# VectorE's second pass as one written-out sequence for four tiles, with mixes split and squares moved to ScalarE

**Trace summary.** The page is one execution under the profiler, slowest core; times in us unless marked ns, Lnnn a source line. Parts: engine busy times, 40 slices in busy tenths (PEclk is TensorE's granted clock), DMA queues, the critical chain, the costliest instruction groups (busy, mean ns, idle before and its releaser), DMA issues.

```text
span 1162.1 us, 24606 instructions; the slowest of 8 cores (1140.3 to 1162.1 us)
## 1 busy us (share of the span) xinstructions
PE 1045.8 (90%) x7696; PEld 590.7 (51%) x7696; DVE 887.7 (76%) x1721; ACT 645.5 (56%) x1044; POOL 163.4 (14%) x183
## 2 busy tenths in 40 slices
PE   2798999999999988798998898999999999899996
PEld 1244554545555544354555555555555555555553
DVE  2657586968769669688878878878878878888774
ACT  5366677777778554254454554545555555455551
POOL 2002022011120114002102102102102102102100
PEclk9799999999999999799999999999999999999998
DMA  8999789674642899542443543544553653644330
GB/s 174 174 183 205 186 152 225 124 174 164 127 149 53 207 168 267 150 137 96 151 137 115 170 154 110 182 165 134 186 192 133 186 191 120 182 165 154 120 119 37
DMA packets 83867, 180.53 MB, mean 155 GB/s; under 512 B 7840, under 2 KB 30368, under 8 KB 83744
## 3 DMA queue, kind: packets, MB, share of 16 engines
q1 hardware_dynamic: 57712, 105.49, 29.7%
q0 software_dynamic: 26032, 73.47, 28.3%
HBM read 134.84 MB, written 58.79 MB: 167 GB/s over the span
## 4 chain that ended last, share of the span: by engine, by line
PE 51%; DVE 19%; DMA 15%; issue 11%; ACT 3%; DVEq 1%; SPq 1%; POOL 0%; another core or an unknown queue 0%; ACTq 0%; POOLq 0%
PE PS L526 22%; PE PS L646 18%; DMA b_XS<-xn_sp 11%; DVE b_xr L925 4%; DMA a_wpk<-wqkv 3%; PE PS L590 3%; ACT b_e L782 2%; DVE b_x L1049 2%; PE PS L572 1%; DVE b_e L966 1%; DVE b_X L904 1%; DVE b_r L1039 1%; PE PS L567 1%; PE PS L490 1%; PE PS L481 1%
## 5 line engine op out<-in xcount | busy, mean ns | idle before, releaser
L782 ACT ACTIVATE b_e<-PS,s_con 128x512 bf16<-128x512 f32 (+1 forms) x368 | 219.5, 632 | 175.8 <-PE PS L572 156.7
L646 PE MATMUL PS<-s_wv,b_ka 128*128 128x512 bf16 x512 | 123.8, 386 | 25.1 <-DVE b_r L1039 19.9
L646 PE MATMUL PS<-b_xk,s_wk 128*128 128x512 bf16 x512 | 119.9, 379 | 15.0 <-DVE b_x L1049 13.1
L646 PE MATMUL PS<-b_wo,b_hf 128*128 128x512 bf16 x512 | 123.7, 386 | 10.3 <-DVE b_hf L1070 10.3
L526 PE MATMUL PS<-a_xf,a_wpk 128*128 128x512 bf16 x512 | 121.2, 391 | 6.4 <-DMA a_wpk<-wqkv 6.2
L526 PE MATMUL PS<-a_xf,a_wpv 128*128 128x512 bf16 x512 | 120.5, 391 | 5.4 <-DMA a_wpv<-wqkv 4.0
L646 PE MATMUL PS<-s_wr,b_xr 128*128 128x512 bf16 x512 | 121.9, 382 | 2.7 <-DVE b_x L1049 1.9
L882 DVE TENSOR_TENSOR a_cv<-a_cv,a_tmp 128x2048 bf16<-128x2048 bf16 x96 | 117.0, 1219 | 3.1 <-DVE a_cv L882 3.1
L526 PE MATMUL PS<-a_xf,a_wpq 128*128 128x512 bf16 x512 | 116.9, 379 | 0.0
L860 DVE TENSOR_SCALAR a_tmp<-a_vh,s_cw 128x512 bf16<-128x512 bf16 x384 | 109.2, 351 | 6.1
L470 POOL DMA_DIRECT2D y<-b_x x32 | 18.0, 562 | 561.7 <-DVE b_x L1049 515.0
(11 more groups left out here) (98 smaller groups left out, 1809.8 us busy)
## 6 DMA issues: line engine op xcount, KB each, us to landing
b_x<-x SPq DMA_DIRECT2D x32, 512.0 KB, 5.8
y<-b_x POOLq DMA_DIRECT2D x32, 512.0 KB, 3.0
b_vf<-v_sp SPq DMA_DIRECT2D x40, 258.0 KB, 4.9
a_x<-x SPq DMA_DIRECT2D x20, 512.0 KB, 10.7
b_kf<-k_sp SPq DMA_DIRECT2D x40, 256.0 KB, 4.0
v_sp<-a_vt POOLq DMA_DIRECT2D x8, 1032.0 KB, 7.2
b_vn<-v_sp SPq DMA_DIRECT2D x32, 258.0 KB, 3.6
xn_sp<-a_xf POOLq DMA_DIRECT2D x8, 1024.0 KB, 17.8
```

What stands on the lines that cost most here:

```text
L646: last = e.matmul(bank(n % 3), lhs, rhs, start=(kc == 0), stop=(kc == 7), skip_group_check=True)
L782: e.activation(dst, src, AF.Exp, bias=s_con[:, 0:1], scale=SCL).then_inc(SM["ac_e"], 1)
```

**Starting point.**

- median of 3 runs: 1176.61 us (1166.84 to 1177.75)
- profiled execution, its own time; span of its slowest core: 1163.63 us; 1162.1 us
- busy over the span: PE 90%, DVE 76%, ACT 56%, POOL 14%
- 900 to 1000 us, busy us of 100: PE 94.52, DVE 82.76, ACT 53.46, POOL 14.43; granted clock 1.00
- 600 to 700 us, busy us of 100: PE 90.33, DVE 82.09, ACT 50.44, POOL 11.13; granted clock 1.00
- tap product of the first pass, line 860, 128x512 bf16, tensor_scalar: 351 ns
- sum of the first pass, line 882, 128x2048 bf16: 1219 ns
- exp of q, line 788, 128x1024 bf16: 1060 ns

**Reference program.**

```python
xn = layernorm(x)
# attention on xn, with the residual of xn
q, k, v = split(xn @ Wqkv)
# keys at offsets 0, 1, 2, 4, ..., 4096 back
w = softmax(where(valid, q . k[pos - offset] / sqrt(d), -inf))
tele = sum(w * v[pos - offset])
conv = causal_depthwise_conv(v, conv_w, 7 taps)
fq, fk = elu(q) + 1, elu(k) + 1
low = (fq @ (fk^T v)) / (fq . sum(fk) + 1e-6)
attn = xn + (tele + conv + low) @ Wo
# mixed feed-forward on xn
xr = mu_r * xn + (1 - mu_r) * xn_prev
xk = mu_k * xn + (1 - mu_k) * xn_prev
ffn = sigmoid(xr @ W_r) * (square(relu(xk @ W_k)) @ W_v)
y = x + attn + ffn
```

**Modification.**

- GpSimd's squares of relu(k) become Square activations on ScalarE, after the relu and the exponentials of the same step.
- relu(q) is written by ScalarE into b_fq; VectorE only adds the clipped exponential to it.
- A mix is no longer one scalar_tensor_tensor of 128x512; it is a product (tensor_scalar, 128x512), and one addition for four heads (128x2048). The difference X - XS comes in four parts.
- VectorE's operations of the second pass are no longer placed by TensorE's steps but by a fixed list of 128 calls, `period`, that covers four tiles and is repeated; a call that falls outside the data does nothing. `low` and `t1` are cut into their single operations (add, reciprocal, product), which the list places apart.
- The loads of X and the dense blocks wait for the new counts. TensorE's order is unchanged.

```diff
-            e.wait_ge(SM["dv_xr"], st)
+            e.wait_ge(SM["dv_xr"], 2 * st)
...
-        def square(st, b):
-            e.wait_ge(SM["ac_k"], 8 * st + b + 1)
-            e.tensor_tensor(b_ka[:, b, :], b_ka[:, b, :], b_ka[:, b, :], ALU.mult).then_inc(SM["po_ka"], 1)
-
-        for b in range(8):
-            square(0, b)
         for g in range(NG):
             d = dense_at(g)
-            if d is None:
-                continue
-            if d[0] == "K":
-                square(d[1], d[2])
-            if d[0] == "W" and d[2] == 1:
+            if d is not None and d[0] == "W" and d[2] == 1:
...
-                    e.wait_ge(SM["dv_xk"], a + 1)
+                    e.wait_ge(SM["dv_xk"], 2 * a + 2)
...
-                    e.wait_ge(SM["po_ka"], 8 * (a // 4 + 1))
+                    e.wait_ge(SM["ac_ka"], 8 * (a // 4 + 1))
...
+        def square(st, b):
+            e.wait_ge(SM["ac_k"], 8 * st + b + 1)
+            e.activation(b_ka[:, b, :], b_ka[:, b, :], AF.Square).then_inc(SM["ac_ka"], 1)
+
         for b in range(8):
             relu_k(0, b)
+            if b > 0:
+                square(0, b - 1)
...
+            if r >= 2:
+                e.wait_ge(SM["pe_d"], RING[("L", r - 2, 2)] + 1)
+            e.activation(b_fq[:, r % 2, :, :], b_q[:, r % 4, :, :], AF.Relu).then_inc(SM["ac_fq"], 1)
 
         fq_exp(0)
+        square(0, 7)
...
+            if d is not None and d[0] == "K":
+                square(d[1], d[2])
...
+        def diff(st, q):
+            if not due("diff", st, q, NST):
+                return
+            if q == 0:
+                e.wait_ge(SM["d_X"], 32 * (st + 1))
+            mix_n[q] = own(e.tensor_tensor(b_X[:, 2 * q:2 * q + 2, :], b_X[:, 2 * q:2 * q + 2, :], b_XS[:, 2 * q:2 * q + 2, :],
+                                           ALU.subtract))
 
...
-            inst = e.scalar_tensor_tensor(b_xk[:, h, :], b_X[:, h, :], s_muk[:, h:h + 1], b_XS[:, h, :], ALU.mult, ALU.add)
-            if h == 7:
-                inst.then_inc(SM["dv_xk"], 1)
+            if h % 2 == 0:
+                after(mix_n[h // 2])
+            inst = e.tensor_scalar(b_xk[:, h, :], b_X[:, h, :], s_muk[:, h:h + 1], None, ALU.mult)
+            if h % 4 == 3:
+                inst.then_inc(SM["dv_mk"], 1)
+
+        def sum_k(st, q):
+            if not due("sum_k", st, q, NST):
+                return
+            e.wait_ge(SM["dv_mk"], 2 * st + q + 1)
+            e.tensor_tensor(b_xk[:, 4 * q:4 * q + 4, :], b_xk[:, 4 * q:4 * q + 4, :], b_XS[:, 4 * q:4 * q + 4, :],
+                            ALU.add).then_inc(SM["dv_xk"], 1)
 
...
-            inst = e.scalar_tensor_tensor(b_xr[:, h, :], b_X[:, h, :], s_mur[:, h:h + 1], b_XS[:, h, :], ALU.mult, ALU.add)
-            if h == 7:
-                inst.then_inc(SM["dv_xr"], 1)
-
-        mix_n, made, added = [0], [0], [0]
+            inst = e.tensor_scalar(b_xr[:, h, :], b_X[:, h, :], s_mur[:, h:h + 1], None, ALU.mult)
+            if h % 4 == 3:
+                inst.then_inc(SM["dv_mr"], 1)
+
+        def sum_r(st, q):
+            if not due("sum_r", st, q, NST):
+                return
+            e.wait_ge(SM["dv_mr"], 2 * st + q + 1)
+            e.tensor_tensor(b_xr[:, 4 * q:4 * q + 4, :], b_xr[:, 4 * q:4 * q + 4, :], b_XS[:, 4 * q:4 * q + 4, :],
+                            ALU.add).then_inc(SM["dv_xr"], 1)
+
...
+        def fq_min(r):
+            if not due("fq_min", r, 0, NT):
+                return
+            e.wait_ge(SM["ac_fq"], 2 * r + 1)
+            done["min", r] = own(e.tensor_scalar(b_eq[:], b_eq[:], 1.0, None, ALU.min))
+
+        def fq_sum(r):
+            if not due("fq_sum", r, 0, NT):
+                return
+            e.wait_ge(SM["ac_fq"], 2 * r + 2)
+            after(done["min", r])
+            e.tensor_tensor(b_fq[:, r % 2, :, :], b_fq[:, r % 2, :, :], b_eq[:], ALU.add).then_inc(SM["dv_fq"], 1)
+
...
+        def period(st):
+            r = 4 * st
+            h_out(r)
+            low_rcp(r + 1, 0)
+            masks(r + 1, 2)
+            low_mul(r + 1, 0)
+            diff(st + 1, 0)
+            v_out(r, 1)
+            y_sum(r)
+            low_add(r + 1, 1)
+            w_out(r, 0)
+            low_rcp(r + 1, 1)
+            low_mul(r + 1, 1)
+            mix_k(st + 1, 0)
+            w_out(r, 1)
+            diff(st + 1, 1)
+            rden(r + 1, 0)
+            fq_min(r + 2)
+            masks(r + 1, 3)
+            t1(r + 1, 0)
+            fq_sum(r + 2)
+            low_add(r + 1, 2)
+            masks(r + 2, 0)
+            low_rcp(r + 1, 2)
+            rden(r + 1, 1)
+            low_mul(r + 1, 2)
+            t1(r + 1, 1)
+            mix_k(st + 1, 1)
+            h_sum(r + 1)
+            mix_k(st + 1, 2)
+            v_out(r + 1, 0)
+            v_out(r + 1, 1)
+            y_sum(r + 1)
+            mix_k(st + 1, 3)
+            diff(st + 1, 2)
+            low_add(r + 2, 0)
+            h_out(r + 1)
...
+            mix_r(st + 1, 0)
+            low_rcp(r + 3, 0)
+            low_mul(r + 3, 0)
+            masks(r + 3, 2)
+            v_out(r + 3, 1)
+            mix_r(st + 1, 1)
+            mix_r(st + 1, 2)
+            y_sum(r + 3)
+            w_out(r + 2, 0)
+            low_add(r + 3, 1)
+            mix_r(st + 1, 3)
...
+            fq_sum(r + 5)
+            v_out(r + 4, 0)
+            low_add(r + 5, 0)
...
-        fq_out(0)
-        for g in range(NG):
-            st, p = g // 32, g % 32
-            d = dense_at(g)
...
-            if g % 8 == 7 and g // 8 + 1 < NT:
-                fq_out(g // 8 + 1)
-            if st + 1 < NST and p == 11:
-                mix_n[0] = mix_d(st + 1)
-            if st + 1 < NST and 12 <= p < 28 and p % 2 == 0:
-                mix_k(st + 1, (p - 12) // 2)
-            if st + 1 < NST and p >= 29:
-                mix_r(st + 1, p - 29)
-            if 1 <= st < NST and p < 5:
-                mix_r(st, 3 + p)
+        sum_r(0, 0)
+        sum_r(0, 1)
+        fq_min(0)
+        fq_sum(0)
+        for st in range(-2, NST + 2):
+            period(st)
```

More of the change, by code:

```diff
@@ L246, in build_nc @@
               "dv_m", "dv_t1", "dv_lo", "dv_h", "dv_ht", "dv_v", "dv_y1", "dv_w", "dv_fq", "dv_xk", "dv_xr",
-              "po_rstd", "po_halo", "po_ka"]
+              "dv_mk", "dv_mr", "po_rstd", "po_halo", "ac_ka"]
     SM = {n: stck.enter_context(nc.semaphore(n)) for n in names}
@@ L623, in dense @@
                 if a % 4 == 0:
-                    e.wait_ge(SM["dv_xr"], a // 4 + 1)
+                    e.wait_ge(SM["dv_xr"], 2 * (a // 4) + 2)
                 if a == 0:
@@ L819, in vector_prog, with due @@
     def vector_prog(e):
-        cnt = [0]
+        cnt, mix_n, done, seen = [0], [0] * 4, {}, set()
+        def due(what, i, j, n):
+            if not 0 <= i < n or (what, i, j) in seen:
+                return False
+            seen.add((what, i, j))
+            return True
         def own(inst):
@@ L900, in conv_done @@
             return 2 * st + 2 if st < NST - 1 else 2 * st + 1
-        def mix_d(st):
-            e.wait_ge(SM["d_X"], 32 * (st + 1))
-            return own(e.tensor_tensor(b_X[:], b_X[:], b_XS[:], ALU.subtract))
+        def diff(st, q):
[5 more added lines that the diff above has]
+                                           ALU.subtract))
         def mix_k(st, h):
+            if not due("mix_k", st, h, NST):
+                return
             if h == 0:
@@ L912, in mix_k @@
                     e.wait_ge(SM["pe_d"], RING[("K", st - 1, 7)] + 1)
-                after(mix_n[0])
-            inst = e.scalar_tensor_tensor(b_xk[:, h, :], b_X[:, h, :], s_muk[:, h:h + 1], b_XS[:, h, :], ALU.mult, ALU.add)
-            if h == 7:
-                inst.then_inc(SM["dv_xk"], 1)
+            if h % 2 == 0:
[9 more added lines that the diff above has]
+                            ALU.add).then_inc(SM["dv_xk"], 1)
         def mix_r(st, h):
+            if not due("mix_r", st, h, NST):
+                return
             if h == 0:
@@ L924, in mix_r @@
                     e.wait_ge(SM["pe_d"], RING[("R", 4 * st - 1, 1)] + 1)
-            inst = e.scalar_tensor_tensor(b_xr[:, h, :], b_X[:, h, :], s_mur[:, h:h + 1], b_XS[:, h, :], ALU.mult, ALU.add)
-            if h == 7:
-                inst.then_inc(SM["dv_xr"], 1)
-        mix_n, made, added = [0], [0], [0]
+            inst = e.tensor_scalar(b_xr[:, h, :], b_X[:, h, :], s_mur[:, h:h + 1], None, ALU.mult)
[7 more added lines that the diff above has]
+                            ALU.add).then_inc(SM["dv_xr"], 1)
+        made, added = [0], [0]
         e.memset(a_vt[:], 1.0).then_inc(SM["dv_init"], 1)
@@ L952, in vector_prog @@
                 e.wait_ge(SM["d_c"], 48)
-                mix_n[0] = mix_d(0)
+                for q in range(4):
+                    diff(0, q)
                 for h in range(H):
                     mix_k(0, h)
+                sum_k(0, 0)
+                sum_k(0, 1)
                 fk(st)
@@ L959, in vector_prog, with masks @@
             conv(st, 1, 0, 7)
```

(180 more changed lines are left out.)

**Outcome.** Faster: a run takes 4.9% less time than it did.

The changed kernel took 1112.55 us (median of 4 runs, 1110.51 the fastest) against 1171.72 us for the kernel before in the same comparison: a ratio of 0.951, 95% interval 0.946 to 0.956. The forecast was 1146 us, between 1122 and 1172 us, so the gain was 59 us where 30 were expected.

A forecast was written before the change was run, and what follows sets the result against it. The prediction took TensorE's waits for VectorE's results in the second pass, about 45 us, as nearly all there was to win. It expected two thirds back, 30 us, giving 1146 us, between 1122 and 1172 us.

The forecast's parts named there:

- VectorE's releases: Second pass: TensorE does nearly all the work; its longest waits on another engine are for VectorE's results, 25.7 us in 420 us.
- 45 us of such waits: Second pass: 25.7 us of TensorE's waits on VectorE, scaled to some 650 us and raised for lighter early tiles.
- VectorE's work would shrink by 9 to 10 us per four tiles: Second pass: squares leave GpSimd, mixes go from 13.0 to 10.5 us, fq sums save 2.2 us, of VectorE's 71 us.
- the squares' part: Second pass: masks took 1.79 us beside a GpSimd square, 0.96 without; eight squares cost VectorE up to 6.6 us per four tiles.
- this shorter work is what pays, with the order as an extra: Second pass: VectorE's work shortens by 9 to 10 us per four tiles; the order also puts sums TensorE awaits ahead of mixes.
- two thirds of the 45 us: Second pass: the share of TensorE's waits on VectorE expected back, 30 us, giving 1146 us.
- ScalarE has room: Second pass: ScalarE, busy 53%, takes about 9 us more per four tiles; single exponentials can come a microsecond later.
- The fear that the fixed order holds VectorE at operations whose inputs are not there: Second pass: with delayed exponentials, half a microsecond of new waits per tile over 32 tiles gives 1193 us; slower had chance 0.09.

**Why the prediction was right in direction and half the size.**

**Main cause.** The gain comes mostly from the order of VectorE's operations, not from their being fewer or shorter. With the new fixed order (which cuts the difference, low and t1 into parts) and all the old operations (mixes and fq in one operation each, squares on GpSimd) the kernel took 1122.18 us, a ratio of 0.960 (0.952 to 0.967), or 47 us by 0.040 times 1172 us. With all the new operations in the old order it took 1154.76 us, 0.986 (0.978 to 0.994), some 16 us. Both together give 0.951. What both shorten is TensorE's waits on VectorE. From the first store of y to the last, which mark the ends of the first and the last tile of 128 rows, they come to (median of the 8 cores of one execution each):

| kernel | first store at us | first to last store us | TensorE's waits on VectorE us | TensorE busy us |
|---|---|---|---|---|
| before | 488.0 | 662.3 | 48.7 | 605.6 |
| order alone | 479.9 | 629.1 | 24.4 | 600.8 |
| operations alone | 490.8 | 643.5 | 26.8 | 606.5 |
| both | 482.9 | 614.7 | 7.1 | 598.4 |

By these waits the two are nearly alike, 24.3 and 21.9 us. So the waits do not explain why the order brings three times as much of the kernel's time. What sets the two apart is an earlier first store, some 5 us less busy time of TensorE (why either moved stays open), and above all the slowest core, which sets the kernel's time. With the order alone the 8 cores need 628.9 to 634.3 us from first to last store; with the operations alone 631.7 to 654.4 us, because on some of them VectorE still stands at the difference X - XS until XS (the rows of xn_prev, loaded from HBM) has landed: 1.0 and 1.7 us on its two fastest cores, 11.8 and 16.3 us on its two slowest. Its cores 2 and 7 lie 22.1 us apart: 14.9 us of TensorE's waits on VectorE and 7.3 us of its busy time, at a mean granted clock of 1.00 and 0.98. At the median core the order brings 33 us between the stores and the operations 19.

**What the order does.** VectorE runs its program in order, and TensorE's next block needs the PSUM bank that a W sum or V product frees. The timeline of VectorE before shows a W sum behind work that nothing waits for so soon:

```profile
877.54 0.95 DVE L966 TENSOR_TENSOR b_e<-b_e,s_mask 128x1536 uint16<-128x1536 uint16 x1
...
879.41 0.41 DVE L1021 TENSOR_SCALAR b_eq<-b_eq 128x1024 bf16<-128x1024 bf16 x1
879.93 1.23 DVE L1025 SCALAR_TENSOR_TENSOR b_fq<-b_q,b_eq 128x1024 bf16<-128x1024 bf16 x1
881.08 0.75 DVE L925 SCALAR_TENSOR_TENSOR b_xr<-b_X,s_mur,b_XS 128x512 bf16<-128x512 bf16 x1
881.74 0.68 DVE L1049 TENSOR_TENSOR b_x<-b_x,PS 128x512 f32<-128x512 f32 x1
```

and TensorE's timeline what that costs, the W block that is summed and the K block that waits for its bank:

```profile
876.04 1.89 PE L646 MATMUL PS<-b_wo,b_hf 128*128 128x512 bf16 x8
...
882.57 1.67 PE L646 MATMUL PS<-b_xk,s_wk 128*128 128x512 bf16 x7 [1.44 <-DVE b_x L1049]
```

The block ended at 877.9 us and its sum began at 881.74 us, 3.8 us later. In the changed kernel, at the same place of the sequence, the block and the K block behind (its first four matmuls), and in VectorE's timeline the sum:

```profile
839.28 1.89 PE L636 MATMUL PS<-b_wo,b_hf 128*128 128x512 bf16 x8
...
844.20 1.03 PE L636 MATMUL PS<-b_xk,s_wk 128*128 128x512 bf16 x4
```

```profile
842.00 0.68 DVE L1132 TENSOR_TENSOR b_x<-b_x,PS 128x512 f32<-128x512 f32 x1
...
842.70 0.39 DVE L1102 TENSOR_SCALAR b_eq<-b_eq 128x1024 bf16<-128x1024 bf16 x1
```

The sum begins 0.8 us after the block's end (841.17 us), before the work for fq, and the K block waits for nothing.

**The second piece of the order** is the place of the difference X - XS, which waits for a load. In the kernel before it stood ahead of the V product. On core 2:

```profile
819.27 2.29 DVE L904 TENSOR_TENSOR b_X<-b_X,b_XS 128x4096 bf16<-128x4096 bf16 x1 [2.92 <-DMA b_XS<-xn_sp]
821.66 0.75 DVE L914 SCALAR_TENSOR_TENSOR b_xk<-b_X,s_muk,b_XS 128x512 bf16<-128x512 bf16 x1
822.33 0.68 DVE L1039 SCALAR_TENSOR_TENSOR b_r<-b_r,PS 128x512 f32<-128x512 f32 x1
```

```profile
823.64 3.19 PE L646 MATMUL PS<-s_wv,b_ka 128*128 128x512 bf16 x7 [4.04 <-DVE b_r L1039]
```

TensorE waited 4.04 us and then ran the block at half pace. Put back at that step in the changed kernel, the difference lengthens the time from first to last store by 18 us (633 against 615 us, median of cores 0 to 3), and TensorE then waits for the sum of fq, which also stands behind it (11.6 to 23.2 us). But it is not the whole order: with the difference and the xk mixes two steps later in the kernel before, that time stayed at 663 us (662 before). TensorE's waits for V products fell there from 13.3 to 6.2 us, but those for W sums, now nearer to the mixes, rose from 18.9 to 27.1 us. How the rest of the order divides (sums ahead of mixes, low and t1 cut into pieces) was not tried.

**The steps of the prediction.**

- That VectorE's releases, and not its busy share, bound TensorE in the second pass: right. It counted 45 us of such waits; from first to last store the profile has 48.7 us.
- That VectorE's work would shrink by 9 to 10 us per four tiles: right by busy time (887.7 to 809.5 us over 8 groups of four, 9.8 us), and partly by luck. Its sum was one of durations, and the durations of VectorE's operations, added up, fell from 947.4 to 886.2 us, 7.7 us per four tiles; the rest is records that overlap more in the new order. Within it the squares' part was too high: 4.3 us per four tiles measured when they alone went to ScalarE, up to 6.6 us assumed. The 6.6 us suppose that each of eight squares lengthens a mask by 0.83 us; in the trace before only 16 of the 64 masks of 128x1536 ran beside a square, at 1.60 us on average.
- That this shorter work is what pays, with the order as an extra: wrong in its weights. The shorter work alone brought some 16 us and the new order alone 47 us. The squares, the first item of the argument, bring nothing that can be told in the kernel's time, in the old order (ratio 0.997, 0.993 to 1.001) or the new (0.951 with them on GpSimd too). In the old order the median core did gain 9 us from first to last store (652.9 us), but the slowest nothing (661.7 us).
- That two thirds of the 45 us come back, 30 us: this is the term that was mis-sized, and the prediction gave no reason for the share. With the order as an extra only, it left a third of the waits standing. 41.6 of 48.7 us came back: the new order took away half of them by itself (24.3 us), and the new operations alone nearly as much (21.9 us).
- Nothing was counted outside those waits. Between the slowest cores of the two profiles (spans of 1162.1 and 1109.0 us) 7.8 us lie before the first store, at the passage between the passes, and 45.4 us between first and last store: 41.9 us of waits on VectorE and 6.1 us of TensorE's busy time, less 2.6 us of other idle time. Why the first store came earlier and why TensorE's busy time fell stays open. The other 6 us of the 59 are not divided: the profiled execution of the kernel before, 1163.63 us, was 8 us below the median, and its executions spread from 1162 to 1178 us.
- That ScalarE has room: right. With 63 us more work, TensorE's waits on its exponentials were 3.1 us between 500 and 1085 us, 4.6 us before.
- The fear that the fixed order holds VectorE at operations whose inputs are not there came true in the letter: VectorE waits 45.7 us for low blocks and 30.4 us for weighted sums between 500 and 1085 us. That idle time cost little: TensorE's waits on VectorE in the same stretch are 3.4 us.

**The squares and the shared way into SBUF.** In the kernel before a mask that began at 890.32 us took 1.79 us beside a square that GpSimd had begun at 890.10 us; a mask without one took 0.96 us. The Trainium skill, page "SBUF — State Buffer", section "Who interferes with whom", says that a VectorE instruction with two SBUF inputs contends with a GpSimd instruction that reads SBUF, and that the order of issue decides which of the two blocks. The trace agrees: there the mask came second and was the longer one, and the loss can fall on either side. Put back on GpSimd in the changed kernel, the squares took 1440 ns on average between 500 and 1085 us, 1161 ns in the kernel before, while VectorE's busy time rose by only 16 us. In the old order, taking them off GpSimd had saved it 34 us.

**What to carry to other kernels.**

An engine that runs its program in order and is busy three quarters of the time can still bound the kernel: look at how long after a block's end its PSUM bank is read, and at what stands ahead of that read in the program. Put the reads that free a bank first and what waits for a load behind them, before making the work cheaper: here the order alone gave 47 us of the kernel's time and the cheaper operations alone 16 us, 33 and 19 us on the median core between first and last store. The kernel's time is that of its slowest core, so look at every core for waits on loads before trusting a sum made from one. When waits are all of one kind, ask what would still hold them once the order is free, and don't take a round share of them.

**What the runs showed of the hardware that was not expected.**

A stop of TensorE for some 4 us in the middle of the pass costs more than its length. Granted clock on core 2 of the kernel before around its wait of 4.04 us (stretch, its length, TensorE busy, clock, share of DMA, GB/s):

```profile
800.00:820.00 20.00, 18.10 (x157) 1.00 0.79 232
820.00:840.00 20.00, 16.03 (x114) 0.83 0.20 75
840.00:860.00 20.00, 18.98 (x162) 1.00 0.43 150
```

The seven matmuls after it took 3.19 us, where seven of a later block on that core took 1.67 us: the lower of the two levels, 1.2 GHz instead of 2.4. Between 500 and 1080 us the clock fell below full in at least one stretch of 20 us on 7 of the 8 cores before, on six with the new operations alone, and on none of the changed kernel or with the new order alone. At the median core these falls are little of the gain: with the difference and the xk mixes two steps later in the kernel before, no core's clock fell in that time either, and first to last store took 663.2 us (662.3 before).
